# The first stage of a cross-attention and MoE kernel with fp32 transposes, ScalarE normalising, and the first maxima inside the stage

## The edit

- VectorE no longer normalises. It computes `shift` = -mean x rstd, and ScalarE writes the normalised tile in fp32.
- TensorE transposes the fp32 tile itself, five blocks instead of ten fp16 ones, into four PSUM banks that hold the scores and the output later. ScalarE writes the high fp16 part from PSUM to the staging tile, and then VectorE subtracts it from PSUM to get the low part. GpSimd's subtraction is gone.
- The first sixteen maxima use other PSUM banks than the transposes now: three are put behind each of tiles 11 to 14, and the last four behind tile 15. The split of the gate weights moves to tile 11.
- The weight preparation on GpSimd still waits for all transposes and stores.

```diff
-            psS = [pb(st, f"psS{i}", [P, S], F32) for i in range(3)]
+            psSO = pb(st, "psSO", [P, 4, S], F32)
+            psS = [psSO[:, i] for i in range(3)]
+            psO = psSO[:, 3]
             psM = pb(st, "psM", [P, 2, 2, S], F32)
-            psO = pb(st, "psO", [P, S], F32)
-            psG = psO[:, 0:DC * E].rearrange("p (c e) -> p c e", e=E)
-            psT = psM[:].rearrange("p i a s -> p (i a s)").bitcast(F16).rearrange("p (i a k s) -> p i a k s", i=2, a=2, s=P)
+            psG = psM[:, 1, 1, 0:DC * E].rearrange("p (c e) -> p c e", e=E)
+            psT = psSO[:].rearrange("p (i a) s -> p i (a s)", i=2)[:, :, 0:XC].rearrange("p i (k s) -> p i k s", s=P)
...
+            FIRST_MAX = 11
+
+            def early_max(n):
+                first = 3 * (n - FIRST_MAX)
+                items = [(u, t, h) for u in range(2) for t in range(ST) for h in range(HALF)]
+                return items[max(first, 0):max(first + 3, 0)] if n < NT - 1 else items[max(first, 0):]
...
                 def _(pe):
-                    def turn(n, a):
-                        pe.wait_ge(s_part[a], n + 1)
+                    def turn(n):
+                        pe.wait_ge(s_xn, n + 1)
+                        if n % ST == 0:
+                            pe.wait_ge(s_cin[n // ST], 16 * ST if n < ST else 16)
                         if n >= 2:
-                            pe.wait_ge(s_evac[a], n - 1)
+                            pe.wait_ge(s_evac[1], n - 1)
                         for k in range(BLK):
-                            last = nc.tensor.transpose(psT[:, n % 2, a, k], part[:, n % 4, a, k * P:(k + 1) * P], identh[:])
-                        last.then_inc(s_turned[a], 1)
+                            last = nc.tensor.transpose(psT[:, n % 2, k], xc[:, n, k * P:(k + 1) * P], identf[:])
+                        last.then_inc(s_turned, 1)
...
                     for n in range(NT):
-                        for a in range(NPART):
-                            turn(n, a)
...
+                        turn(n)
+                        if n == FIRST_MAX - 1:
+                            pe.wait_ge(s_gw, 16)
+                            for c in range(DC):
+                                last = nc.tensor.transpose(psG[:, c], gw[:, c * P:(c + 1) * P], identf[0:E, 0:E])
+                            last.then_inc(s_gT2, 1)
+                        if n < NT - 1:
+                            for item in early_max(n):
+                                max_scores(*item)
                     for a in range(NPART):
                         pe.wait_ge(s_evac[a], NT)
-                    for u in range(2):
-                        for t in range(ST):
-                            for h in range(HALF):
-                                max_scores(u, t, h)
-                        if u == 0:
-                            turn_max(0)
+                    turn_max(0)
+                    for item in early_max(NT - 1):
+                        max_scores(*item)
...
                 def _(dve):
...
-                    def norm(n):
+                    def shift_of(n):
                         dve.wait_ge(s_sdev, n + 1)
...
                         nc.vector.reciprocal(rstd[:, n % 4:n % 4 + 1], sdev_a[:, n % 4:n % 4 + 1]).then_inc(s_rstd, 1)
                         dve.wait_ge(s_rstd, n + 1)
-                        nc.vector.tensor_scalar(dst, src, mv[:, n % 4, 0:1], rstd[:, n % 4:n % 4 + 1],
-                                                ALU.subtract, ALU.mult).then_inc(s_xn, 1)
+                        nc.vector.scalar_tensor_tensor(shift[:, n % 4:n % 4 + 1], mv[:, n % 4, 0:1], -1.0,
+                                                       rstd[:, n % 4:n % 4 + 1], ALU.mult, ALU.mult).then_inc(s_shift, 1)
-                    def evac(n):
+                    def low_part(n):
                         b, t = n // ST, n % ST
-                        dve.wait_ge(s_turned[0], n + 1)
-                        nc.vector.tensor_copy(stage[:, b, 0, :, t * P:(t + 1) * P], psT[:, n % 2, 0, 0:BLK]).then_inc(s_evac[0], 1)
+                        dve.wait_ge(s_evac[0], n + 1)
+                        nc.vector.tensor_tensor(stage[:, b, 1, :, t * P:(t + 1) * P], psT[:, n % 2],
+                                                stage[:, b, 0, :, t * P:(t + 1) * P], ALU.subtract).then_inc(s_evac[1], 1)
...
                     for n in range(NT):
                         if n + 2 < NT:
                             stats(n + 2)
-                        norm(n)
+                        shift_of(n)
                         if n + 2 < NT:
                             aggregate(n + 2)
+                        if n == FIRST_MAX:
+                            split_gate()
                         if n:
-                            evac(n - 1)
-                    evac(NT - 1)
-                    for u in range(2):
-                        for t in range(ST):
-                            for h in range(HALF):
-                                maximum(u, t, h)
...
+                            low_part(n - 1)
+                            for item in early_max(n - 1):
+                                maximum(*item)
+                    low_part(NT - 1)
+                    for item in early_max(NT - 1):
+                        maximum(*item)
...
                 def _(act):
-                    def split_high(n):
...
-                        nc.scalar.activation(part[:, n % 4, 0], xc[:, n], ACT.Copy).then_inc(s_part[0], 1)
+                    def norm(n):
+                        act.wait_ge(s_shift, n + 1)
+                        src = xin[:, n].rearrange("p (u g f) -> p u f g", g=G, f=HD)
+                        dst = xc[:, n, 0:D].rearrange("p (u f g) -> p u f g", g=G, f=HD)
+                        nc.scalar.activation(dst, src, ACT.Identity, bias=shift[:, n % 4:n % 4 + 1],
+                                             scale=rstd[:, n % 4:n % 4 + 1]).then_inc(s_xn, 1)
-                    def evac(n):
+                    def high_part(n):
                         b, t = n // ST, n % ST
-                        act.wait_ge(s_turned[1], n + 1)
-                        nc.scalar.activation(stage[:, b, 1, :, t * P:(t + 1) * P], psT[:, n % 2, 1, 0:BLK], ACT.Copy)\
-                            .then_inc(s_evac[1], 1)
+                        act.wait_ge(s_turned, n + 1)
+                        nc.scalar.activation(stage[:, b, 0, :, t * P:(t + 1) * P], psT[:, n % 2], ACT.Copy).then_inc(s_evac[0], 1)
...
                     for n in range(NT):
                         if n + 2 < NT:
                             deviation(n + 2)
-                        split_high(n)
+                        norm(n)
                         if n:
-                            evac(n - 1)
-                    evac(NT - 1)
+                            high_part(n - 1)
+                    high_part(NT - 1)
```

More of the change, by code:

```diff
@@ L131, in xattn_ffn_kernel @@
             xc = early(0, NT * XC, F32).rearrange("p (n d) -> p n d", d=XC)
-            part = early(0, 4 * NPART * XC, F16).rearrange("p (i a d) -> p i a d", i=4, a=NPART)
             stage = early(1, B * NPART * BLK * S, F16).rearrange("p (b a k s) -> p b a k s", b=B, a=NPART, k=BLK)
-            identh = early(0, P, F16)
             bst = sb(st, "bst", [P, 4, 6], F32)
@@ L141, in xattn_ffn_kernel @@
             rstd = sb(st, "rstd", [P, 4], F32)
+            shift = sb(st, "shift", [P, 4], F32)
             qs = sb(st, "qs", [P, NSLOT, HALF, S], F16)
@@ L168, in xattn_ffn_kernel @@
             s_bst, s_mv, s_sdev, s_rstd, s_xn = (sem(st, f"a_{n}") for n in ("bst", "mv", "sdev", "rstd", "xn"))
-            s_part = [sem(st, f"a_part{i}") for i in range(NPART)]
-            s_turned = [sem(st, f"a_turned{i}") for i in range(NPART)]
+            s_shift, s_turned = sem(st, "a_shift"), sem(st, "a_turned")
             s_evac = [sem(st, f"a_evac{i}") for i in range(NPART)]
@@ L326, in max_scores @@
                             pe.wait_ge(s_mfree, at - 1)
+                        if at == 1:
+                            pe.wait_ge(s_gwf, 1)
                         for i in range(2):
@@ L367, in values @@
                             last.then_inc(s_pv, 1)
-                    pe.wait_ge(s_id, 5)
+                    pe.wait_ge(s_id, 3)
                     for n in range(NT):
-                        for a in range(NPART):
-                            turn(n, a)
[L373 to L376, removed]
+                        turn(n)
[7 more added lines that the diff above has]
+                                max_scores(*item)
                     for a in range(NPART):
                         pe.wait_ge(s_evac[a], NT)
-                    for u in range(2):
-                        for t in range(ST):
-                            for h in range(HALF):
-                                max_scores(u, t, h)
-                        if u == 0:
-                            turn_max(0)
+                    turn_max(0)
```

(39 more changed lines are left out.)

## The computation

```python
def layernorm(x):
    return (x - mean(x)) / sqrt(var(x) + 1e-5)

def xattn(q, k, v):                       # k = v = ctx
    qh = q.reshape(b, s, 8, 4, 16).transpose(0, 2, 3, 1, 4)
    kh = vh = k.reshape(b, s, 8, 16).transpose(0, 2, 1, 3)
    attn = softmax(einsum('bkgsd,bktd->bkgst', qh, kh) / 4)
    return einsum('bkgst,bktd->bkgsd', attn, vh)   # back to b, s, 512

x = x + xattn(layernorm(x), ctx, ctx)
x = x + ffn(layernorm(x))                 # top-2 of 8 experts, and a shared expert
```

## Where the time went without the edit

| | |
|---|---|
| three runs, us | 844.11, 844.47, 841.43 (median 844.11) |
| profiled execution, us | 845.57 (its span 843.8) |
| mean granted TensorE clock | 0.982 |
| PE, DVE, ACT, POOL busy, share of span | 87%, 64%, 53%, 52% |

### One profiled run, no edit

One profiled execution on the slowest core, in us unless ns is written; L12 is line 12 of the kernel. 1 busy time (PEld: TensorE's weight loads), 2 busy tenths in 40 slices (PEclk: granted clock), 3 DMA queues, 4 the chain that ended last, 5 costly groups with the idle time before them and its releaser, 6 DMA issues.

```text
span 843.8 us, 16298 instructions
## 1 busy us (share of the span) xinstructions
PE 733.6 (87%) x5784; PEld 357.7 (42%) x5784; DVE 536.5 (64%) x860; ACT 445.3 (53%) x855; POOL 440.9 (52%) x416
## 2 busy tenths in 40 slices
PE   2457999999999999999956789969999999999995
PEld 1221222222232222222214556636666666666663
DVE  8978899999999999999655684322332332332322
ACT  3543888888888888888863412212333333333331
POOL 5646999999899999998400026501222222222220
PEclk9999999999999999999987999989999999999999
DMA  7585454454545454544346027722544444444437
GB/s 249 155 226 150 130 148 136 139 139 125 136 138 147 131 154 130 142 142 122 98 145 228 26 100 264 258 93 46 94 76 89 85 79 90 87 77 96 81 39 249
DMA packets 86171, 110.55 MB, mean 131 GB/s; under 512 B 42072, under 2 KB 53912, under 8 KB 86032
## 3 DMA queue, kind: packets, MB, share of 16 engines
q1 hardware_dynamic: 67856, 59.50, 25.8%
q0 software_dynamic: 17664, 49.77, 22.9%
q10 hardware_dynamic: 576, 0.26, 0.1%
HBM read 63.60 MB, written 49.17 MB: 134 GB/s over the span
## 4 chain that ended last, share of the span: by engine, by line
PE 71%; DVE 9%; issue 6%; ACT 6%; DMA 4%; POOL 3%; SPq 1%; ACTq 0%; POOLq 0%; DVEq 0%
PE psO L363 15%; PE psY L947 13%; PE psH L921 12%; PE psU L921 11%; PE psS L352 7%; PE psM L329 6%; PE psXT L894 3%; ACT pr L538 2%; POOL W L604 2%; PE psGT L932 2%; PE psM L344 2%; ACT ot L554 2%; DVE nmax L443 2%; DVE psM L452 2%; DVE yo L457 2%
## 5 line engine op out<-in xcount | busy, mean ns | idle before, releaser
L443 DVE TENSOR_REDUCE nmax<-psM 128x2 f32<-128x1024 f32 x256 | 300.9, 1220 | 25.1 <-PE psM L329 24.9
L538 ACT ACTIVATE pr<-psS 128x512 f32<-128x512 f32 x512 | 276.1, 592 | 71.4 <-PE psS L352 68.9
L859 POOL DMA_INDIRECT sum_scratch<-yo,num x39 | 60.7, 1557 | 218.3 <-ACT yo L1030 180.8
L363 PE MATMUL psO<-pr,va 128*32 128x256 f32 x2048 | 165.6, 395 | 9.0 <-ACT ot L554 8.1
L921 PE MATMUL psH<-W,xh 128*128 (+1 forms) x440 | 136.9, 318 | 2.9 <-issue 2.8
L921 PE MATMUL psU<-W,xh 128*128 (+1 forms) x440 | 137.0, 318 | 0.0
L329 PE MATMUL psM<-ks,qs 48*128 48x512 f16 x512 | 108.3, 404 | 27.6 <-DVE yo L457 20.1
L1092 DVE SCALAR_TENSOR_TENSOR gg<-psU,gg 128x352 f32<-128x352 f32 x55 | 28.9, 525 | 143.4 <-ACT gg L1012 143.4
L1012 ACT ACTIVATE gg<-psH 128x352 f32<-128x352 f32 x55 | 25.4, 463 | 163.1 <-PE psU L921 163.1
L352 PE MATMUL psS<-qs,ks 49*128 49x512 f16 x512 | 106.5, 390 | 0.0
L947 PE MATMUL psY<-W,gh 128*128 (+1 forms) x330 | 98.2, 379 | 6.5 <-issue 4.1
(11 more groups left out here) (139 smaller groups left out, 860.6 us busy)
## 6 DMA issues: line engine op xcount, KB each, us to landing
wst<-in_L_ffn_w_dram POOLq DMA_DIRECT2D x32, 352.0 KB, 3.8
slots_in_scratch<-zrow POOLq DMA_DIRECT2D x32, 322.5 KB, 4.9
xt<-slots_in_scratch SPq DMA_DIRECT2D x39, 258.0 KB, 3.0
q_scratch<-W SPq DMA_DIRECT2D x24, 256.0 KB
qs<-q_scratch SPq DMA_DIRECT2D x64, 96.0 KB, 2.4
xr<-sum_scratch SPq DMA_DIRECT2D x19, 256.0 KB, 5.0
W<-in_x_dram SPq DMA_DIRECT2D x16, 256.0 KB, 8.9
yo<-in_x_dram SPq DMA_DIRECT2D x32, 128.0 KB, 2.7
```

Of the source, the lines that this page charges most:

```text
L363: last = nc.tensor.matmul(psO[32 * g:32 * g + 32, cols], va[:, u // UN * ST + t, k * VW:k * VW + 32], pr[:, t % 2, g, cols], start=(t == 0 ...
L443: nc.vector.tensor_reduce(to, psM[:, at % 2], AX.X, ALU.max, negate=True).then_inc(s_mfree, 1)
L538: nc.scalar.activation(pr[:, t % 2, g], psS[at % 3][:], ACT.Exp, scale=SCALE / Q_SCALE).then_inc(s_sfree, 1)
L859: nc.gpsimd.indirect_dma_start(out=sum_d, out_offset=bass.IndirectOffsetOnAxis(ap=num[:, r % 4].bitcast(U32), axis=0), in_=yo[:, (K_ROUTED ...
```

## On the chip

Change in run time: +2.4%.

The kernel got slower: 863.75 us median of four runs (862.94 to 864.02) against 843.85 us before (four runs), a ratio of 1.0238 with a 95% interval of 1.022 to 1.0256. The profiled execution took 864.02 us (span 862.3 us, mean granted clock 0.976). VectorE was busy for 521.5 us (536.5 before), GpSimd for 413.7 us (440.9 before), ScalarE for 453.3 us (445.3 before): two engines do less, and the kernel takes longer.

What follows compares the result with a forecast made beforehand. Only the stretch ahead of attention was to change, bound by VectorE and ScalarE waiting for each other: 3.3 us a tile, then twelve maxima, the last tiles, stores and row; first score matmul some 9 us later, 853 us, range 847 to 858.

Steps and rivals of the forecast that it cites:

- the two engines wait for each other once a tile: Ahead of attention: VectorE's low part and ScalarE's high part wait in a round, so a tile takes 3.3 us.
- ScalarE's normalising: In each tile's round: about 0.6 us, for 512 of the 640 columns that take 0.72.
- the other terms of the tile, with the overlap: Statistics 0.68, three small VectorE operations 0.45, deviation 0.29, high part 0.72, low part about 0.8, less some 0.2 us overlap.
- The way to attention: From last high part through stores and unit 0's row: row sent near 80.5 us, first score matmul some 9 us later.
- The low part of tile 11: On VectorE, ahead of the maxima: ends near 50 us, with the first low part near 13 us.
- the last high part: End of the chain of tiles and maxima: ready near 72 us, and only then can the last batch's stores start.
- the forecast's own terms: Behind tile 11 near 50 us: twelve maxima at 1.14 us, last four tiles about 3.3, 2.4, 2.4 and 1.6 us.
- the stores took 7.6 us to the row: Last batch's stores ahead of unit 0's row in one queue: 8.6 us, as in the kernel before.
- GpSimd's later start on the weights: GpSimd's weight preparation starts later, which attention should cover; no time given.
- The maxima: Between the last tiles: twelve at 1.14 us each follow in one chain with the last four tiles.
- The other side: ScalarE runs ahead, VectorE never waits: 2.1 us a tile, attention starts near 66 us, about 837 us; no chance given separately.

## Review

### Why the prediction was wrong

It said slower, 853 us with a range of 847 to 858; the time was 863.75 us. The direction and the mechanism held; one term was mis-sized, and the slowdown was about twice the one forecast.

- **Main cause, as forecast: the two engines wait for each other once a tile.** VectorE's low part of tile n - 1 (the fp16 remainder) waited for ScalarE's high part, which stood behind the normalising of tile n and the deviation of tile n + 2, and that deviation waited for an aggregate that VectorE issues just ahead of the low part. The two engines took turns, and a tile cost the sum of both: 3.87 us. With the low part moved one tile later on VectorE, and every operation kept, a tile cost 1.95 us and the kernel took 839.13 us instead of 863.75. Undoing this wait alone is worth 24.6 us, more than the whole loss; without it the change is a gain of 0.4 to 0.8%.
- **The step that failed: ScalarE's normalising, put at "about 0.6 us" a tile.** The term was scaled by columns from a ScalarE copy of 640 columns with contiguous reads (0.72 us). The normalising reads every 16th fp32 value, to permute the heads, and has a scale and a bias of one value per partition. It took 1.23 us, 1.13 from its start to the next operation. So a tile took 3.87 us instead of 3.3; the other terms of the tile, with the overlap, came out less than 0.1 us off together. With contiguous reads, which leave out the permutation, it took 0.80 us, a tile 3.44 us, and the kernel 855.71 us, inside the forecast range. So 0.43 us of the 0.63 by which the term was short is the strided read; what of the other 0.20 belongs to the scale and the bias no run separates. The price was to be seen in the kernel before: the same permuted read on VectorE took 0.72 us when GpSimd was quiet, and the same operation with contiguous reads, in the experts, 0.54. The Trainium skill (SBUF — State Buffer, section Door 1: The DMA port swizzle) says that the memory has lines of 16 bytes and that a read that goes to a new line each time pays for it. The read here goes 64 bytes on at each step within a group of four, and the traces agree, for ScalarE (1.23 us strided, 0.80 contiguous) and for VectorE (0.72 and 0.54). The Trainium skill (ScalarE: Activation LUTs, section What ACT_TABLE_LOAD costs) gives 186 ns, 93 more for each operand of one value per partition and 0.833 ns for each element; by that the contiguous form would be about 0.80 us (an estimate from that page). The run with contiguous reads measured 0.800.
- **The way to attention, as forecast.** Attention starts with the first score matmul, which waits for unit 0's row of maxima, and the row is sent behind the stores of the last batch, which wait for the last high part. The low part of tile 11, behind which the maxima begin, was to end near 50 us and ended at 56.7; the last high part was to be ready near 72 and was at 80.5. Of this 8.5 us, 6.7 are the rounds up to tile 11, and 1.8 come behind it, where the forecast's own terms add up to 73.4 us (72.6 up to the last high part), not 72. From there the stores took 7.6 us to the row (8.6 forecast) and the row 3.4 us to the first score matmul (2.0 forecast). That matmul came 18.2 us later than before (91.5 against 73.3), where 9 were forecast; the difference is 8.5 us from the tiles and some 0.4 from the rest. That GpSimd's later start on the weights would be covered held: it began at 91.7 us instead of 69.9, and was done 24.8 us before its next work, which comes behind attention.
- **The maxima, as forecast.** The twelve put between the last tiles were added to their chain nearly in full. With all sixteen put behind the last tile the last high part started 13.8 us earlier and the kernel took 858.36 us, 5.4 us less. With the low part one tile later as well, their place made no difference that the runs show (837.53 and 839.13 us, intervals that overlap): the last tile was ready 9.8 us earlier, but the stores of the batch before still held SyncE's queue, and the row left no earlier (61.7 and 61.2 us).
- **The other side.** If VectorE never waited, a tile was to take 2.1 us and the kernel 837. This kernel didn't do that, but the one with the low part one tile later nearly did: VectorE stood idle for 3.0 us in all ahead of the low parts, a tile took 1.95 us, and the kernel 839.13.
- **Left open.** The first score matmul is 18.2 us later, the medians are 19.9 us apart. Of the 1.7 us between, 1.4 is that the two profiled executions, whose spans differ by 18.5 us, were not the median ones. The stretch from the last score matmul to the end, whose code is the same, took 411.7 us before, 414.7 in the changed kernel and 417.0 with the low part one tile later; of the 7.7 us by which attention began earlier there than before, 3.2 are left in the profiled span (4.7 in the medians). These lengths go with the granted clock of TensorE from 20 to 60 us behind the last score matmul, in each a mean of the levels 2.4 and 1.2 GHz: 0.91 of full speed before, 0.80 in the changed kernel, 0.68 with the low part one tile later. That the clock is the cause, and why it differed there, no run tested.

### What to carry to other kernels

When work moves between two engines, write down for both the order in which they issue, and look for a round: A waits for something that stands behind an operation of B, which waits for an operation that A issues just ahead. Such a round costs about the sum of both engines (3.87 us a tile here), and work put where the other engine has nothing left to do lengthens it; here, taking one result one tile later undid it. What then set the start of attention was the next in line, the queue of stores. And when an operation moves to another engine, price it by a row with the same access pattern on that engine, as a permuted read that added about 0.18 us on VectorE added 0.43 us on ScalarE.

### What was not expected of the hardware

- ScalarE normalised 512 fp32 columns in 1.23 us when it read every 16th value and in 0.80 us with contiguous reads. VectorE did the strided form in 0.72 us in the kernel before, and the contiguous one, in the experts, in 0.54 us.
- In the kernel before, VectorE's strided normalising took 1.80 us in most tiles, where a GpSimd subtraction of 1.39 us began just before it, and 0.72 us where none ran beside it (at 47.96 us, with the subtraction starting at 48.52).
- Five fp32 transposes of 128x128 took 1.33 us and five fp16 ones 0.71 us; in the rounds no engine waited for them, not even at 1.95 us a tile. Only the last tile's high part did.
